# One of the last weighed one-hots made by GpSimd, and three up-projection groups left for after the coefficients

## The chip, the cores and the metric

The kernel runs on one Trainium2 chip, on 8 cores that work alone: each takes two of the sixteen batch elements ("batches" 0 and 1 from here on) and all of the weights. The metric is the device time of one execution in microseconds, which is that of the slowest core. Engines are named as the profile names them: PE is TensorE, DVE is VectorE, ACT is ScalarE, POOL is GpSimd, SP is SyncE (here only a DMA queue).

## The reference, cut to what matters

A gated cross-attention block is followed by a product-key feed-forward layer. The change lies in the second:

```python
def _L0_ffn_ref(x, Wq, keys, e_down, e_up):          # B, T, D = 2, 128, 256
    q = (x @ Wq).reshape(b, t, H, 2, DK)             # H, K, DK = 4, 8, 64; NK = 128
    s1, i1 = top_k(einsum('bthd,hkd->bthk', q[..., 0, :], keys[:, :, 0, :]), K)
    s2, i2 = top_k(einsum('bthd,hkd->bthk', q[..., 1, :], keys[:, :, 1, :]), K)
    all_scores = (s1[..., :, None] + s2[..., None, :]).reshape(b, t, H, K * K)
    final_scores, pk_idx = top_k(all_scores, K)      # 8 of 64 pairs
    final_indices = take_along_axis(i1 * NK + i2, pk_idx)   # clipped to E = 2048 experts
    hidden = silu(einsum('btd,bthkd->bthk', x, e_down[final_indices]))
    hidden = hidden * relu(final_scores)
    return einsum('bthk,bthkd->btd', hidden, e_up[final_indices])
x = x + tanh(g_xattn[0]) * attention(layernorm(x), ctx_2048, ...)
x = x + tanh(g_ffn[0]) * _L0_ffn_ref(layernorm(x), ...)
```

Each token picks 32 experts (4 heads, 8 each) out of 2048 and weighs them by a score.

## The kernel before, in words

**No gather.** The kernel computes the hidden value of all 2048 experts for all 128 tokens of a batch (`hidden`, PE line 1004, in four quarters of 512 experts; ACT applies silu, line 409, into `hs`), multiplies each by a coefficient that is zero for the experts a token did not pick (DVE line 646), and projects all of them up again (`up_project`, PE line 1035). The projection runs over 16 groups of 128 experts that add up in one PSUM bank. One group is one f32 matmul in the program and two records in the trace.

**The coefficients** come from one-hot matrices. An expert's number is split in two, 16 by 128. For every group of four tokens one small matmul chain (`coefficients`, PE line 1022) multiplies `hot2` (the one-hot of the low number) with `w_hot1` (the one-hot of the high number times the score). The score is an f32 split into three bf16 parts, so `w_hot1` has three parts and each of the 32 token groups needs three matmuls. They come in four quarters `c` = 0 to 3, each of eight token groups, and go to four PSUM banks.

**The one-hots** are made by DVE in two halves of the tokens (`one_hots`): per batch two comparisons for `hot1` (line 618), then per half one comparison for `hot2` (line 628) and three multiplications for the parts of `w_hot1` (`weighed`, line 285, parts 0, 1 and 2; for batch 1 they are stored in the bytes of `probs`). Quarters 0 and 1 need the first half, quarters 2 and 3 the second. After the second half DVE multiplies the coefficients into `hs` (`activations`, line 646).

**Order and waits.** Each engine runs a list written out by hand; nothing reorders it. What holds an engine are semaphores. `hot1_made` counts the `hot1` comparisons (4 in all), `hots_ready` the finished halves (3 and 4 are those of batch 1), `coef_filled` the quarters of coefficients, `act_ready` the activation steps. PE's list at its end is: hidden values of batch 1, 14 groups of batch 0's up-projection, the four quarters of batch 1's coefficients, the last two groups of batch 0, then 16 groups of batch 1. The groups of batch 0 wait for nothing that is made late, so they are the work PE does while DVE makes the one-hots. POOL's list holds a few memsets and four times `rstd` (line 330), one column each; it ends with that of the second layer norm of batch 1. SP's and ACT's queues have no transfer between the load of the weights and the store of the first output.

Of the kernel before, what the change touches and what calls it, by code (L numbers as in the profile page):

```python
# [17 lines left out]
B = BATCHES // NCORES  # L18
# [48 lines left out]
NI1 = E // NK  # L67
# [13 lines left out]
def program(nc, x, ctx_t, wq, wk, wv, wo, fwq, keys_t, down_t, up, small_in, c_max, c_near, c_base, c_iota, out):  # L81
    st = ExitStack()
    with st:
# [6 lines left out]
        def sem(name):  # L90
            return st.enter_context(nc.semaphore(name))
# [163 lines left out]
        sims_ready = sem("sims_ready")  # L255
        hot1_made = sem("hot1_made")
        hots_ready = sem("hots_ready")
        h_filled = sem("h_filled")
        hs_ready = sem("hs_ready")
        coef_filled = sem("coef_filled")  # L260
# [5 lines left out]
        def paired(values, half, n):  # L266

            v = values[:, NG // 2 * half:NG // 2 * (half + 1)].rearrange("p (q e) -> p q e", e=2)
            return v.unsqueeze(2).broadcast_to([128, NG // 4, n, 2])

        def numbers(iota, n):

            return iota.rearrange("p (n e) -> p n e", e=2).unsqueeze(1).broadcast_to([128, NG // 4, n, 2])
# [8 lines left out]
        def weighed(engine, b, half, part):  # L282

            qs = slice(NG // 4 * half, NG // 4 * (half + 1))
            return engine.tensor_tensor(w_hot1[b][:, part, qs], hot1[b][:, qs], paired(w_parts[b][:, part, :], half, 4 * NI1), ALU.mult)  # L285
# [30 lines left out]
        @block.gpsimd  # L316
        def _(pool):
            pool.memset(half_neg[:, :], -0.5).then_inc(pool_cleared, 1)
            pool.memset(v_near[:, :, :, :, :], 1.0).then_inc(pool_cleared, 1)
            pool.memset(v_far[:, :, :, :, :], 0.0).then_inc(pool_cleared, 1)  # L320
            pool.wait_ge(pool_cleared, 2)
            pool.memset(v_near[0:KB, :, 0, :, :], 0.0).then_inc(v_set, 1)
            pool.wait_ge(pool_cleared, 3)
            pool.wait_ge(v_set, 1)
            for i in range(len(FAR)):
                pool.memset(v_far[QB * i:QB * i + QB, :, :, i, D:D + 1], 1.0).then_inc(v_set, 1)

            def norm(b, var_sem, var_eps, rstd, rstd_sem):
                pool.wait_ge(var_sem, b + 1)
                pool.tensor_tensor(rstd[b][:, :], var_eps[b][:, :], half_neg[:, :], ALU.pow).then_inc(rstd_sem, 1)  # L330

            pool.wait_ge(v_set, 3)
            norm(0, var_ready, var_eps, rstd, rstd_ready)
            norm(1, var_ready, var_eps, rstd, rstd_ready)
            norm(0, var2_ready, var_eps2, rstd2, rstd2_ready)
            norm(1, var2_ready, var_eps2, rstd2, rstd2_ready)

        @block.scalar
        def _(act):
# [114 lines left out]
        def _(dve):  # L454
# [71 lines left out]
            def att_residual(b):  # L526
                dve.wait_ge(wo_done, b + 1)
                v.scalar_tensor_tensor(out=x_in[b][:, :], in0=att_ps[b][:, 0:HID], scalar=gates[:, 0:1], in1=x_in[b][:, :],
                                       op0=ALU.mult, op1=ALU.add).then_inc(x2_ready, 1)
# [5 lines left out]
            def ffn_norm(b):  # L535
                dve.wait_ge(rstd2_ready, b + 1)
                norm_apply(x_in[b], mv2[b], rstd2[b], xn2[b], xn2_ready)
# [75 lines left out]
            def one_hots(b):  # L613
                if b == 0:
                    dve.wait_ge(iota_loaded, 16)
                halves = [slice(NG // 4 * half, NG // 4 * (half + 1)) for half in range(2)]
                for half, qs in enumerate(halves):
                    v.tensor_tensor(hot1[b][:, qs], numbers(iota1, 4 * NI1), paired(ib[:, 0, :], half, 4 * NI1),  # L618
                                    ALU.is_equal).then_inc(hot1_made, 1)
                if b == 0:  # L620
                    att_normalise(1, 0)
                    dve.wait_ge(hot1_made, 1)
                    weighed(v, 0, 0, 0)
                    att_normalise(1, 1)
                for half, qs in enumerate(halves):
                    if b == 0 and half == 1:
                        ffn_norm(1)
                    v.tensor_tensor(hot2[b][:, qs], numbers(iota2, NK), paired(ib[:, 1, :], half, NK), ALU.is_equal)  # L628
                    dve.wait_ge(hot1_made, 2 * b + half + 1)
                    for part in range(1 if b == 0 else 0, 3):  # L630
                        last = weighed(v, b, half, part)
                    last.then_inc(hots_ready, 1)
                    if b == 0 and half == 0:
                        att_residual(1)
                        ffn_stats(1)
                        dve.wait_ge(hot1_made, 2)
                        weighed(v, 0, 1, 0)
# [70 lines left out]
        def _(pe):  # L708
# [300 lines left out]
            def coefficients(b, cs=range(4)):  # L1009

                for c in cs:
                    if c % 2 == 0:
                        pe.wait_ge(hots_ready, 2 * b + c // 2 + 1)
                    if b and c >= 2:
                        pe.wait_ge(sims_ready, 4 * B)
                    elif b or c >= 2:
                        pe.wait_ge(act_ready, c + 3 if b else c - 1)
                    to = coef_ps[b][c].rearrange("p (g n) -> p g n", g=8)
                    for gi in range(8):
                        gg = 8 * c + gi  # L1020
                        for part in range(3):
                            last = nc.tensor.matmul(to[:, gi, :], hot2[b][:, gg // 2, :, gg % 2], w_hot1[b][:, part, gg // 2, :, gg % 2],  # L1022
                                                    start=(part == 0), stop=(part == 2))
                    last.then_inc(coef_filled, 1)

            def up_project(b, groups=range(NI1)):
                if b == 0 and 0 in groups:
                    pe.wait_ge(up_loaded, 16)
                    pe.wait_ge(sims_ready, 4 * B)
                if b == 0:  # L1030
                    pe.wait_ge(act_ready, 4)
                else:
                    pe.wait_ge(act_ready, 8 if groups[-1] < NI1 // 2 else 10)
                for a in groups:
                    last = nc.tensor.matmul(up_ps[b][:, 0:HID], hs[b][:, a, :], up_sb[:, a, :], start=(a == 0), stop=(a == NI1 - 1))  # L1035
                if NI1 - 1 in groups:
                    last.then_inc(up_done, 1)
# [67 lines left out]
            hidden(1, 1)  # L1105
            hidden(1, 2)
            hidden(1, 3)
            up_project(0, range(NI1 - 2))
            coefficients(1)
            up_project(0, range(NI1 - 2, NI1))  # L1110
            up_project(1, range(NI1 // 2))
            up_project(1, range(NI1 // 2, NI1))

# [104 lines left out]
```

## Time and profile before

| | us |
|---|---|
| three runs: median (lowest to highest) | 98.55 (97.96 to 99.22) |
| the profiled execution | 98.61 |
| its span on the slowest core (core 4) | 96.8 |
| spans of the eight cores | 94.2 to 96.8 |

| engine, core 4 | busy us | share of the span |
|---|---|---|
| PE | 90.4 | 93% |
| DVE | 62.9 | 65% |
| ACT | 30.0 | 31% |
| POOL | 6.2 | 6% |

The profiled execution took 98.61 us by the same clock as the runs; its trace spans 96.8 us from the first to the last instruction of the slowest core, so 1.8 us lie outside of the span. Times in the rows count from the span's start. PE stands for matmuls, PEld for the loads of their weights, which overlap.

### The profile page before, as it was taken

What the parts mean: (1) busy time and instruction counts of PE and PEld (TensorE: products, weight loads), DVE (VectorE), ACT (ScalarE), POOL (GpSimd) and SP (SyncE); (2) the same over time, 40 slices, a digit from 0 to 9 for tenths busy, and PEclk for the clock granted to TensorE, in tenths of its full rate; (3) what the DMA queues carried; (4) which work ended last, traced back from release to release, by engine and by line L of the source; (5) the groups of instructions that cost most, each with busy time, mean ns of one, the idle gap of its engine ahead of it and who ended that gap; (6) DMA issues with size and microseconds to landing.
All of it is one profiled execution on the core that took longest, in us unless ns stands there. A gap on an engine that the chain in (4) does not pass through costs nothing.

```text
span 96.8 us, 2993 instructions; the slowest of 8 cores (94.2 to 96.8 us)
## 1 busy us (share of the span) xinstructions
PE 90.4 (93%) x1304; PEld 74.4 (77%) x1304; DVE 62.9 (65%) x213; ACT 30.0 (31%) x66; POOL 6.2 (6%) x14
## 2 busy tenths in 40 slices
PE   6749999999999999999999999999999999699990
PEld 2127977676787876976768999998999988598860
DVE  0223355993024559979999596796999999992001
ACT  0520030067942311371896654336124200000000
POOL 7720020000000020000000000300000000000000
PEclk9999999999999999999999999999999999999999
DMA  0999940000007998990000000000000000001001
GB/s 21 201 238 244 324 162 7 0 0 7 7 0 237 298 257 285 343 317 14 0 7 3 7 0 0 0 7 0 0 10 0 0 0 0 0 7 54 0 0 54
DMA packets 5037, 7.53 MB, mean 78 GB/s; under 512 B 480, under 2 KB 3904, under 8 KB 4768
## 3 DMA queue, kind: packets, MB, share of 16 engines
q1 hardware_dynamic: 4304, 6.55, 22.5%
q10 hardware_dynamic: 720, 0.79, 3.1%
q8 instruction: 10, 0.16, 0.7%
q14 instruction: 3, 0.02, 0.1%
HBM read 7.08 MB, written 0.26 MB: 76 GB/s over the span
## 4 chain that ended last, share of the span: by engine, by line
PE 72%; DVE 19%; DMA 3%; issue 1%; ACT 1%; POOL 1%; POOLq 0%
PE banks L713 39%; PE banks L1035 8%; PE banks L1004 8%; PE banks L969 4%; DMA x_in<-x 3%; DVE probs L285 3%; PE banks L1022 3%; DVE hots L628 2%; DVE top_i L555 2%; PE banks L985 2%; PE banks L950 2%; PE banks L768 2%; PE banks L933 2%; DVE top_s L546 2%; DVE hots L618 1%; DVE hs L646 1%
## 5 line engine op out<-in xcount | busy, mean ns | idle before, releaser
L1004 PE MATMUL banks<-xn_t,down_sb 128*128 128x128 f32 x128 | 15.5, 277 | 0.0
L1004 PEld LDWEIGHTS banks<-xn_t,down_sb 128*128 128x128 f32 x128 | 14.8, 192 | 0.2 <-issue 0.2
L1035 PE MATMUL banks<-up_sb,hs 128*128 128x256 f32 x64 | 14.2, 381 | 0.0
L1035 PEld LDWEIGHTS banks<-up_sb,hs 128*128 128x128 f32 x64 | 12.0, 190 | 1.5
L373 ACT ACTIVATE probs<-banks 128x512 f32<-128x512 f32 x16 | 8.4, 601 | 3.4 <-PE banks L713 3.4
L409 ACT ACTIVATE hs<-banks 128x512 f32<-128x512 f32 x8 | 4.8, 595 | 9.3 <-PE banks L1004 9.2
L713 PE MATMUL banks<-q_op,k_op 32*32 32x128 f32 (+1 forms) x224 | 7.4, 284 | 0.0
L495 DVE TENSOR_REDUCE m_neg<-banks 128x4 f32<-128x640 f32 x8 | 6.5, 813 | 0.0
L486 DVE TENSOR_TENSOR q_op<-banks,small 128x512 f32<-128x512 f32 x4 | 2.8, 691 | 5.7 <-PE banks L713 5.7
L713 PEld LDWEIGHTS banks<-k_op,q_op 32*128 32x128 f32 x128 | 5.1, 186 | 1.7 <-issue 1.7
L713 PE MATMUL banks<-k_op,q_op 32*128 32x160 f32 (+2 forms) x128 | 6.3, 295 | 0.0
L713 PEld LDWEIGHTS banks<-q_op,k_op 32*32 32x32 f32 (+1 forms) x224 | 5.4, 138 | 1.1 <-ACT probs L373 0.2
L768 PE MATMUL banks<-const-bfloat16-1.0 128*128 128x512 bf16 x12 | 5.5, 629 | 0.8 <-PEq L1204 0.8
L330 POOL TENSOR_TENSOR rstd<-var_eps,half_neg 128x1 f32<-128x1 f32 x4 | 2.6, 645 | 55.5 <-DVE var_eps L471 55.5
L646 DVE TENSOR_TENSOR hs<-banks,hs 128x512 f32<-128x512 f32 (+1 forms) x10 | 5.2, 572 | 0.2 <-PE banks L1022 0.2
L651 DVE SCALAR_TENSOR_TENSOR x_in<-banks,gates,x_in 128x256 f32<-128x256 f32 x2 | 1.0, 479 | 6.4 <-PE banks L1035 6.4
L713 PE MATMUL banks<-probs,v_near 128*32 128x128 f32 x128 | 5.1, 276 | 0.0
L628 DVE TENSOR_TENSOR hots<-iotas,ib 128x2048 bf16<-128x2048 bf16 x4 | 4.9, 1218 | 0.0
L469 DVE BATCH_NORM_STATS2 stats<-x_in 128x6 f32<-128x256 f32 x4 | 1.7, 424 | 4.2 <-DMA x_in<-x 4.1
L546 DVE MAX8 top_s<-sims 128x8 f32<-128x128 f32 x16 | 3.3, 278 | 1.6 <-ACT sims L403 1.6
L555 DVE FIND_INDEX8 top_i<-top_s,sims 128x8 uint32<-128x128 f32 x16 | 4.3, 281 | 0.0
L1022 PE MATMUL banks<-probs,hots 128*128 128x64 bf16 x96 | 3.2, 193 | 1.0 <-DVE probs L285 1.0
(104 smaller groups left out, 150.2 us busy)
## 6 DMA issues: line engine op xcount, KB each, us to landing
down_sb<-down_t SPq DMA_DIRECT2D x1, 2048.0 KB, 11.0
up_sb<-up SPq DMA_DIRECT2D x1, 2048.0 KB, 17.1
fwq_sb<-fwq SPq DMA_DIRECT2D x1, 512.0 KB, 6.7
ctx_sb<-ctx_t ACTq DMA_DIRECT2D x2, 128.0 KB, 5.8
x_in<-x SPq DMA_DIRECT2D x2, 128.0 KB, 5.6
wq_sb<-wq ACTq DMA_DIRECT2D x1, 256.0 KB, 5.2
wq_sb<-wq SPq DMA_DIRECT2D x1, 256.0 KB, 6.9
wo_sb<-wo SPq DMA_DIRECT2D x1, 256.0 KB, 6.0
```

The costliest lines, as they stand in the source:

```text
L373: nc.scalar.activation(probs[:, kv, :], banks[:, near_bank[b][kv // 2] + kv % 2, :], ACT.Exp).then_inc(near_exp, 1)
L409: nc.scalar.activation(hs[b][:, 4 * c:4 * c + 4, :].rearrange("p a t -> p (a t)"), banks[:, 4 + c % 2, :], ACT.Silu).then_inc(hs_ready, 1)
L495: v.tensor_reduce(m_neg[b][:, kv, 2:4], src[:, :, MAX_AT[2]:MAX_AT[4]].rearrange("p g (n k) -> p g n k", n=2), AX_X, ALU.max, negate=True) ...
L546: best[half].append(mark(v.max(top_s[b][:, half, h], sims[b][:, half, h])))
L555: last = v.max_index(top_i[:, half, h], top_s[b][:, half, h], sims[b][:, half, h])
L628: v.tensor_tensor(hot2[b][:, qs], numbers(iota2, NK), paired(ib[:, 1, :], half, NK), ALU.is_equal)
L646: v.tensor_tensor(h, coef_ps[b][c].rearrange("p (g j a) -> p a j g", j=4, a=NI1)[:, first:end], h, ALU.mult).then_inc(act_ready, 1)
L713: return nc.tensor.matmul(out, lhs, rhs, start=start, stop=stop, skip_group_check=True)
L768: nc.tensor.matmul(to, one.broadcast_to([128, 128]), one.broadcast_to([128, 512]), start=True, stop=True)
L1004: last = nc.tensor.matmul(banks[:, 4 + c % 2, i * T:(i + 1) * T], down_sb[:, k, a * NK:(a + 1) * NK], xn2_t[b][:, k, :], start=(k == 0), s ...
L1022: last = nc.tensor.matmul(to[:, gi, :], hot2[b][:, gg // 2, :, gg % 2], w_hot1[b][:, part, gg // 2, :, gg % 2], start=(part == 0), stop=(p ...
L1035: last = nc.tensor.matmul(up_ps[b][:, 0:HID], hs[b][:, a, :], up_sb[:, a, :], start=(a == 0), stop=(a == NI1 - 1))
```

## The change

POOL's list gets one more step at its end: it waits until all four `hot1` comparisons are done and then makes part 2 of `w_hot1` for the second half of batch 1. DVE's list loses that multiplication. A new semaphore `last_weighed` tells PE that POOL's part is there; quarter 2 of batch 1's coefficients waits for it beside `hots_ready`. PE's list is also reordered: 12 groups of batch 0's up-projection, quarters 0 and 1 of the coefficients, one group, quarters 2 and 3, three groups.

```diff
--- before.py
+++ after.py
@@ -255,6 +255,7 @@
         sims_ready = sem("sims_ready")
         hot1_made = sem("hot1_made")
         hots_ready = sem("hots_ready")
+        last_weighed = sem("last_weighed")
         h_filled = sem("h_filled")
         hs_ready = sem("hs_ready")
         coef_filled = sem("coef_filled")
@@ -334,6 +335,8 @@
             norm(1, var_ready, var_eps, rstd, rstd_ready)
             norm(0, var2_ready, var_eps2, rstd2, rstd2_ready)
             norm(1, var2_ready, var_eps2, rstd2, rstd2_ready)
+            pool.wait_ge(hot1_made, 2 * B)
+            weighed(pool, 1, 1, 2).then_inc(last_weighed, 1)
 
         @block.scalar
         def _(act):
@@ -627,7 +630,7 @@
                         ffn_norm(1)
                     v.tensor_tensor(hot2[b][:, qs], numbers(iota2, NK), paired(ib[:, 1, :], half, NK), ALU.is_equal)
                     dve.wait_ge(hot1_made, 2 * b + half + 1)
-                    for part in range(1 if b == 0 else 0, 3):
+                    for part in range(1 if b == 0 else 0, 2 if (b, half) == (1, 1) else 3):
                         last = weighed(v, b, half, part)
                     last.then_inc(hots_ready, 1)
                     if b == 0 and half == 0:
@@ -1011,6 +1014,8 @@
                 for c in cs:
                     if c % 2 == 0:
                         pe.wait_ge(hots_ready, 2 * b + c // 2 + 1)
+                    if (b, c) == (1, 2):
+                        pe.wait_ge(last_weighed, 1)
                     if b and c >= 2:
                         pe.wait_ge(sims_ready, 4 * B)
                     elif b or c >= 2:
@@ -1105,9 +1110,11 @@
             hidden(1, 1)
             hidden(1, 2)
             hidden(1, 3)
-            up_project(0, range(NI1 - 2))
-            coefficients(1)
-            up_project(0, range(NI1 - 2, NI1))
+            up_project(0, range(NI1 - 4))
+            coefficients(1, (0, 1))
+            up_project(0, (NI1 - 4,))
+            coefficients(1, (2, 3))
+            up_project(0, range(NI1 - 3, NI1))
             up_project(1, range(NI1 // 2))
             up_project(1, range(NI1 // 2, NI1))
```

In the order of the instructions this shows at two places. The first is the end of PE's list, from the up-projection of batch 0 on. L1035 (now L1040) is the up-projection, L1022 (now L1027) the coefficients; `hs0` and `hs1` are the hidden values of batch 0 and 1, and x11 with the row ahead of it makes twelve groups. Before:

```order
L1035 MATMUL banks<-up_sb,hs0 128x256 [waits act_ready,sims_ready,up_loaded]
L1035 MATMUL banks<-up_sb,hs0 128x256 x13
L1022 MATMUL banks<-probs,hots1 128x64 [waits act_ready,hots_ready]
L1022 MATMUL banks<-probs,hots1 128x64 x23
L1022 MATMUL banks<-probs,hots1 128x64 [waits act_ready]
L1022 MATMUL banks<-probs,hots1 128x64 x23
L1022 MATMUL banks<-probs,hots1 128x64 [waits sims_ready,hots_ready]
L1022 MATMUL banks<-probs,hots1 128x64 x23
L1022 MATMUL banks<-probs,hots1 128x64 [waits sims_ready]
L1022 MATMUL banks<-probs,hots1 128x64 x23
L1035 MATMUL banks<-up_sb,hs0 128x256 [waits act_ready]
L1035 MATMUL banks<-up_sb,hs0 128x256
```

The same place of the changed kernel:

```order
L1040 MATMUL banks<-up_sb,hs0 128x256 [waits act_ready,sims_ready,up_loaded]
L1040 MATMUL banks<-up_sb,hs0 128x256 x11
L1027 MATMUL banks<-probs,hots1 128x64 [waits act_ready,hots_ready]
L1027 MATMUL banks<-probs,hots1 128x64 x23
L1027 MATMUL banks<-probs,hots1 128x64 [waits act_ready]
L1027 MATMUL banks<-probs,hots1 128x64 x23
L1040 MATMUL banks<-up_sb,hs0 128x256 [waits act_ready]
L1027 MATMUL banks<-probs,hots1 128x64 [waits sims_ready,last_weighed,hots_ready]
L1027 MATMUL banks<-probs,hots1 128x64 x23
L1027 MATMUL banks<-probs,hots1 128x64 [waits sims_ready]
L1027 MATMUL banks<-probs,hots1 128x64 x23
L1040 MATMUL banks<-up_sb,hs0 128x256 [waits act_ready]
```

One group stands between the two pairs of quarters, three instead of two stand behind them, and the third quarter has the new wait.

The second place is the end of POOL's list in the changed kernel, where only the last row is new:

```order
L331 TENSOR_TENSOR rstd<-var_eps,half_neg 128x1 [waits var_ready,v_set]
L331 TENSOR_TENSOR rstd<-var_eps,half_neg 128x1 [waits var_ready]
L331 TENSOR_TENSOR rstd_0<-var_eps_0,half_neg 128x1 [waits var2_ready]
L331 TENSOR_TENSOR rstd_1<-var_eps_1,half_neg 128x1 [waits var2_ready]
L286 TENSOR_TENSOR probs<-hots,w_parts 128x1024 [waits hot1_made]
```

The multiplication stands behind all that POOL did before, waits for the `hot1` comparisons alone, and nothing is queued behind it.

## Rows read from the trace of the kernel before

**Rows 1.** The page: the span, PE's busy time, and PE by 40 slices.
```profile
span 96.8 us, 2993 instructions; the slowest of 8 cores (94.2 to 96.8 us)
PE 90.4 (93%) x1304; PEld 74.4 (77%) x1304; DVE 62.9 (65%) x213; ACT 30.0 (31%) x66; POOL 6.2 (6%) x14
...
PE   6749999999999999999999999999999999699990
```

**Rows 2.** The chain that ended last, core 4: start, us, what.
```profile
83.36 1.29 DVE probs L285 x2
...
84.70 1.63 PE banks L1022 x48
86.33 7.87 PE banks L1035 x36
```

**Rows 3.** Timeline of PE, core 4: start, duration, line, tiles, records, idle before.
```profile
76.07 6.21 PE L1035 MATMUL banks<-up_sb,hs 128*128 128x256 f32 x28
82.11 1.62 PE L1022 MATMUL banks<-probs,hots 128*128 128x64 bf16 x48
84.70 1.63 PE L1022 MATMUL banks<-probs,hots 128*128 128x64 bf16 x48 [0.97 <-DVE probs L285]
```

**Rows 4.** Timeline of DVE, core 4, the same columns.
```profile
77.47 1.29 DVE L618 TENSOR_TENSOR hots<-iotas,ib 128x1024 bf16<-128x1024 bf16 x2
78.68 1.22 DVE L628 TENSOR_TENSOR hots<-iotas,ib 128x2048 bf16<-128x2048 bf16 x1
79.81 1.89 DVE L285 TENSOR_TENSOR probs<-hots,w_parts 128x1024 bf16<-128x1024 bf16 x3
81.62 1.22 DVE L628 TENSOR_TENSOR hots<-iotas,ib 128x2048 bf16<-128x2048 bf16 x1
```

**Rows 5.** Timeline of all engines, core 4, window 84.5 to 88.
```profile
83.96 0.68 DVE L285 TENSOR_TENSOR probs<-hots,w_parts 128x1024 bf16<-128x1024 bf16 x1
84.56 1.61 DVE L646 TENSOR_TENSOR hs<-banks,hs 128x512 f32<-128x512 f32 x3
...
86.36 1.09 DVE L646 TENSOR_TENSOR hs<-banks,hs 128x256 f32<-128x256 f32 x3 [0.19 <-PE banks L1022]
```

**Rows 6.** POOL's groups by line, core 4: count, busy us, mean ns.
```profile
L319 POOL MEMSET v_near<- 128x2048 f32 x1 | 1.8, 1799 | 0.0
L320 POOL MEMSET v_far<- 128x1024 f32 x1 | 0.9, 946 | 0.0
```

**Rows 7.** Timeline of POOL, core 4: `rstd` of batch 0 and 1, second norm.
```profile
35.71 0.55 POOL L330 TENSOR_TENSOR rstd<-var_eps,half_neg 128x1 f32<-128x1 f32 x1 [21.56 <-DVE var_eps L471]
61.50 0.93 POOL L330 TENSOR_TENSOR rstd<-var_eps,half_neg 128x1 f32<-128x1 f32 x1 [25.25 <-DVE var_eps L471]
```

**Rows 8.** Timeline of DVE, core 4, beside those two.
```profile
35.47 0.15 DVE L471 TENSOR_SCALAR var_eps<-mv 128x1 f32<-128x1 f32 x1
...
36.29 0.42 DVE L474 TENSOR_SCALAR xn<-x_in,mv,rstd 128x256 f32<-128x256 f32 x1 [0.66 <-POOL rstd L330]
...
61.34 0.68 DVE L285 TENSOR_TENSOR first_weighed<-hots,w_parts 128x1024 bf16<-128x1024 bf16 x1
```

**Rows 9.** L330 on core 7: min/median/max ns, first and last start.
```profile
L330 POOL TENSOR_TENSOR rstd<-var_eps,half_neg x4: 547/553/927, 4.5 to 58.9; 128x1 f32<-128x1 f32 x4
```

**Rows 10.** PE's longest idle time on core 4, and on core 0.
```profile
6.27 0.66 PE L777 MATMUL banks<-small,xn 128*128 128x128 f32 x2 [1.93 <-DVE xn L474]
...
7.26 0.44 PE L777 MATMUL banks<-small,xn 128*128 128x128 f32 x2 [2.92 <-DMA small<-small_in]
```

**Rows 11.** Windows of core 0: us, PE busy (records), granted clock, DMA, GB/s.
```profile
8.00:9.00 1.00, 1.00 (x6) 0.64 0.98 271
9.00:10.00 1.00, 1.00 (x6) 0.50 1.04 288
10.00:11.00 1.00, 1.00 (x7) 0.50 1.04 290
11.00:12.00 1.00, 1.00 (x8) 0.65 1.03 376
```

## The prediction

> **What bounds the kernel now.** I read the page first. PE is busy for 90.4 of 96.8 us, and its slices read 9 nearly everywhere from the fourth on, except for a 6 in slice 35, around 83 us [rows 1]. So only two things can shorten the run: less work on PE, which this change does not bring, or less idle time on PE. The chain of waits tells where that idle time is decided [rows 2]: DVE's multiplications at L285 run until PE starts the last 48 coefficient records at 84.70, and from there PE is never released by anything else, 1.63 us of coefficients and 7.87 us of up-projection until 94.2. I call 84.70 the gate. PE's timeline shows the same from its side: 28 up-projection records (14 groups) from 76.07, the first 48 coefficient records from 82.11, then 0.97 us of idle time ahead of the gate that DVE ends [rows 3]. DVE's timeline shows ten two-input operations without a gap from 77.47 on [rows 4, 5]: two comparisons for `hot1`, then twice a comparison for `hot2` and three multiplications. The last of them starts at 83.96, takes 0.68 us and ends at 84.64; PE starts 0.06 us later.
>
> **The change, part by part.** (1) *One multiplication leaves DVE.* The last starts at 83.96 and its follower at 84.56 [rows 5], so each costs DVE 0.60 us. DVE's part of the second half is then done at 84.04 instead of 84.64. If nothing else moved, the gate would open at 84.10.
>
> (2) *One group moves from before the gate to behind it* (three groups instead of two). Behind the gate PE has no idle time, so this costs its full length. 36 records take 7.87 us [rows 2], 0.219 each, so two records cost 0.44 us. It is a cost, since before the gate PE has idle time anyway: the 24 records of twelve groups, at (82.11 - 76.07) / 28 = 0.216 us, end at 81.25 [rows 3]; PE then waits until about 81.76 for the first half, which DVE ends at 79.81 + 1.89 = 81.70 [rows 4] and which was hidden before by the two groups; it does 48 records (1.62 us), the one group (0.43), and is at 83.81 before a gate of 84.10. The wait for the first half costs nothing as long as the gate is later than that.
>
> (3) *The activations* of quarter 3 start when its coefficients are filled, 1.63 us behind the gate. The first takes some 0.4 us before batch 1's projection can start (three take 1.09 us [rows 5]); it is covered by the three groups of batch 0 (1.3 us), as it was by two. I cost it at nothing. If two groups were its only cover, 0.88 us would still do.
>
> (4) *POOL's new multiplication, by itself.* The trace has none of that size. From below: POOL writes 2048 columns in 1.80 us and 1024 in 0.95 us [rows 6], 0.83 ns a column, and its two-input operation on one column takes 0.55 us [rows 7]; one pass of 1024 columns on top of that gives 0.55 + 0.85 = 1.40 us. From above: two reads and a write one after the other, three passes, 3.10 us. I take two passes, 0.55 + 1.70 = 2.25 us, since both inputs have to be read and POOL's writes can run beside its reads. The Trainium skill, "GPSIMD Engine Reference", section "Elementwise — side-by-side cycle accounting", gives 4497 ns for a two-input operation of 2048 f32 columns; half of it is an estimate of 2.25 us, by which the sum below stays as it is. The operation may start when the fourth count of `hot1_made` comes, at 77.47 + 1.29 = 78.76 [rows 4]. Undisturbed it would be done near 81.1, and even at 3.10 us near 82.0, two microseconds before the gate.
>
> (5) *POOL beside DVE.* This is the term that decides. In the trace the same operation on POOL, one column by one column, takes 0.55 us while DVE runs nothing (DVE's L471 is over at 35.62 and its next starts at 36.29) and 0.93 us when it meets one of DVE's multiplications at L285 [rows 7, 8]. That one runs from 61.34 to 62.02, POOL's from 61.50 to 62.43: it ends 0.41 us behind DVE's, as if all but its first 0.14 us had waited for DVE to finish. It is no accident of core 4: core 7 has the same 927 ns against a median of 553 [rows 9]. A read of one column found no room in more than 0.3 us of DVE's stream. After 78.76 DVE runs nothing but such operations until 84.04, so POOL is either held until then, or it gets in between two of them and DVE waits instead. Held to the end, POOL is done at 84.04 + 2.25 - 0.14 = 86.15. Let in first, at the end of the `hot2` comparison (78.68 + 1.22 = 79.90), it delays DVE's remaining 4.14 us by the same 2.11 us, to 86.15 again. Either way the gate opens at 86.21 instead of 84.70, 1.51 us later.
>
> The Trainium skill, "SBUF — State Buffer", section "Who interferes with whom", speaks against this change: a DVE instruction with two SBUF inputs contends with a GpSimd instruction that reads SBUF, and the one that issues first has the shared port for the whole instruction. By that rule the time is the 100.6 below, and without it 98.4; the 0.93 us agrees with it.
>
> **The sum.** 1.51 us for the gate and 0.44 us for the moved group give +1.95 us. Made against the profiled execution of 98.61 us this is 100.56; that execution lies 0.06 us above the median of the three runs (98.55), so I forecast 100.5 us. With POOL's operation at 1.40 and 3.10 us the sum is +1.1 and +2.8 us, 99.7 and 101.4. The term below nothing is rival A.
>
> **Rivals.** *A: the two engines do not get in each other's way here.* POOL's operation lasts over many short reads, of which some may slip through at the borders of DVE's operations, and if these and the pauses sufficed, POOL would be done before 84.04. Then the gate is 84.10: -0.60 + 0.44 = -0.16 us, 98.4 us. For it speaks that 5.3 us of room lie between 78.76 and 84.04 for 2.25 us of work; against it, the one meeting that the trace has. The point from which it decides: POOL's end before 84.04 while DVE's multiplications keep their 0.68 us.
>
> *B: partial overlap.* DVE's multiplications take 0.68 us and start every 0.60 us [rows 5], so each has a border where one drains and the next begins, and no row shows whether POOL can read there. If it can, and DVE is delayed for only half of POOL's 2.11 us, the gate opens about 1.05 us later than 84.10. The sum is +1.05 - 0.60 + 0.44 = +0.9 us, 99.4 us.
>
> *C: forecast, and PE's clock falls in the longer wait.* In the forecast PE is idle for 0.5 and 2.4 us (POOL last), or 2.6 and 0.3 us (POOL first) ahead of the gate, against 0.97 us now. At the start of the program core 4's PE idles for 1.93 us and keeps the full clock; core 0's idles for 2.92 us, and then four slices of 1 us with PE fully busy were granted 0.64, 0.50, 0.50 and 0.65 [rows 10, 11], which is the level of 1.2 GHz for about 3 us instead of 2.4 GHz. The clock was lost after the longer idle time and not after the shorter, and the new one lies between. It would cost 0.36 + 0.5 + 0.5 + 0.35 = 1.7 us on a core that meets it, 102.2 us if that is the slowest.
>
> *D: POOL's step does not matter because it is not what PE waits for*, even held: this needs POOL to be done within 0.1 us after DVE, so a duration of 0.3 us, which is under the 0.55 us that it takes for one column. I give it nothing.
>
> **How the numbers follow.** Forecast 0.47 (100.5, its own range 99.7 to 101.4), A 0.27 (98.4), B 0.12 (99.4), C 0.14 (102.2). The three runs before differ by 1.3 us, so each case has some 0.4 us around it. Two in ten may be left out: the upper half of C and of what lies under A's own value. The range is 98.1 to 102.0. A measurement of this kernel can tell about 2% from no change, 1.97 us, so the border is 100.52: the forecast sits on it. I put half of its 0.47 and nearly all of C above it: slower 0.37. Faster by over 2% has no mechanism, 0.01. Within 2% 0.62.
>
> **What would show it.** In the changed kernel's trace: DVE's row of multiplications for the second half has two of them; POOL's new row is at least 1.4 us long. Step 5 is right if POOL's row ends behind 85.5, or if one of DVE's operations between 78.7 and 84 stands at 2 us or more instead of 0.68 or 1.22, and wrong if POOL's row ends before 84 with DVE's durations unchanged. The term of 2.25 us can be read from POOL's row or from DVE's stretched one. Step 2 is right if PE is idle near 81.3 and again ahead of the gate, and if 38 up-projection records follow without a gap. C shows as a granted clock under 1.0 around 85 to 90 on some core. A price of POOL's operation above 3.1 us, or a clock lost on the slowest core, would carry the time over the range.

## The result and the profile after

The changed kernel takes 101.03 us, the median of 21 executions (99.06 to 102.48), against 98.86 us (97.41 to 109.48, 21 executions) for the kernel before. The ratio of the comparison is 1.0161, with a 95% interval of 1.0121 to 1.0201, or about +1.6 us. It is smaller than the +2.2 us between the medians because the comparison leaves out executions that ran markedly longer than the fastest or with one die behind (12 of the changed kernel's 21, many of them through the change itself), just as the counts of lost clocks below leave out those over 105 us, in which some cores, of the kernel before too, were granted only 0.82 to 0.89 of the full clock. The nine executions that remain in the ratio are not free of the effect that is shown below: in eight of them the slowest core had lost its clock for a while. So the ratio does not give the price of the gate by itself; the rows do. By them the change makes the kernel slower, by about 1.5 us on a core that keeps its clock, and by 2.7 us on one that loses it. Over all 21 executions the 106 cores that kept their clock span 96.7 us on average, and the 62 that lost it 98.2.

First a core that kept its clock, core 7 of the changed kernel; the timeline of DVE, start and duration in us. It answers to [rows 4, 5]:

```profile
77.24 1.22 DVE L631 TENSOR_TENSOR hots<-iotas,ib 128x2048 bf16<-128x2048 bf16 x1
78.37 3.59 DVE L286 TENSOR_TENSOR probs<-hots,w_parts 128x1024 bf16<-128x1024 bf16 x3
81.88 1.21 DVE L631 TENSOR_TENSOR hots<-iotas,ib 128x2048 bf16<-128x2048 bf16 x1
83.02 1.28 DVE L286 TENSOR_TENSOR probs<-hots,w_parts 128x1024 bf16<-128x1024 bf16 x2
```

The first half's three multiplications take 3.59 us where they took 1.89. The second half has two of them. A narrower window splits the three: the first alone takes 2.38 us instead of 0.68.

```profile
78.37 2.38 DVE L286 TENSOR_TENSOR probs<-hots,w_parts 128x1024 bf16<-128x1024 bf16 x1
```

POOL's timeline on the same core has the reason:

```profile
77.40 2.81 POOL L286 TENSOR_TENSOR probs<-hots,w_parts 128x1024 bf16<-128x1024 bf16 x1 [16.41 <-DVE hots L621]
```

POOL is released at 77.40, while DVE's `hot2` comparison is running, which ends at 77.24 + 1.22 = 78.46. POOL ends at 80.21, 1.75 us behind that. DVE's multiplication, whose turn came at 78.37, ends 0.54 us behind POOL. POOL first waits for DVE, then DVE waits for POOL. All eight cores show this, with 2.81 us for POOL's row and 3.58 or 3.59 us for DVE's.

PE's timeline of the same core, to be read against [rows 3]:

```profile
74.64 5.35 PE L1040 MATMUL banks<-up_sb,hs 128*128 128x256 f32 x24
82.02 1.63 PE L1027 MATMUL banks<-probs,hots 128*128 128x64 bf16 x48 [2.03 <-DVE probs L286]
83.48 0.67 PE L1040 MATMUL banks<-up_sb,hs 128*128 128x256 f32 x2
84.36 1.62 PE L1027 MATMUL banks<-probs,hots 128*128 128x64 bf16 x48 [0.20 <-DVE probs L286]
85.82 8.45 PE L1040 MATMUL banks<-up_sb,hs 128*128 128x256 f32 x38
```

The last of them was in the same timeline of the kernel before, core 4, with two records less:

```profile
86.17 8.01 PE L1035 MATMUL banks<-up_sb,hs 128*128 128x256 f32 x36
```

From the start of the up-projection to the gate are 84.36 - 74.64 = 9.72 us; before the change they were 84.70 - 76.07 = 8.63 [rows 3]. From the gate to PE's end are 85.82 + 8.45 - 84.36 = 9.91 us; before, 86.17 + 8.01 - 84.70 = 9.48. These are +1.09 and +0.43, +1.52 us together. The longest wait is no longer the one ahead of the gate (0.97 us) but 2.03 us for the first half.

Then a core that lost its clock at the end of that wait, core 5. PE's timeline:

```profile
81.96 2.73 PE L1027 MATMUL banks<-probs,hots 128*128 128x64 bf16 x48 [2.03 <-DVE probs L286]
84.50 1.13 PE L1040 MATMUL banks<-up_sb,hs 128*128 128x256 f32 x2
85.46 1.62 PE L1027 MATMUL banks<-probs,hots 128*128 128x64 bf16 x48
86.92 8.44 PE L1040 MATMUL banks<-up_sb,hs 128*128 128x256 f32 x38
```

and its windows (us, PE busy (records), granted clock, DMA share, GB/s):

```profile
80.00:82.00 2.00, 0.04 (x2) 1.00 0.00 0
82.00:84.00 2.00, 2.00 (x39) 0.50 0.00 0
84.00:86.00 2.00, 2.00 (x33) 0.64 0.04 8
86.00:88.00 2.00, 2.00 (x41) 1.00 0.00 0
```

The same 48 records take 2.73 us instead of 1.63, at a granted clock of 0.50, the level of 1.2 GHz. From the first coefficients to PE's end core 5 takes 95.36 - 81.96 = 13.40 us and core 7 94.27 - 82.02 = 12.25: the clock costs 1.15 us. The second wait is gone on core 5, since DVE catches up while PE is slow. In this execution cores 3, 4, 5 and 6 were granted 0.79 on average between 80 and 88 us, the other four 1.00. The clock need not fall at the very end of the wait: on core 3 the first 48 records still take 1.69 us, and the slow ones are the next 48.

```profile
81.59 1.69 PE L1027 MATMUL banks<-probs,hots 128*128 128x64 bf16 x48 [2.03 <-DVE probs L286]
84.08 2.63 PE L1027 MATMUL banks<-probs,hots 128*128 128x64 bf16 x48
```

From there to PE's end cores 3, 4 and 6 take the same 13.4 us as core 5.

Over the 21 executions with 8 cores each, 62 of 168 cores (37 in 100) show a mean clock under 0.99, and in 20 of the 21 the slowest core is one of these. In the runs of the kernel before that were taken beside the experiments, on four chips, such cores are 15 of 120, 10 of 80, 20 of 176 and 6 of 32 (11 to 19 in 100), and some lose it at the program's start, as [rows 11] show.

### The profile page after: what moved, and what is told of

Read it like the earlier page. It is cut to its first block, busy times and chain, and to the rows that moved or that the text cites. A ratio compares the mean times of both kernels' runs of the same rounds, so it can differ in the third digit from the quotient of the medians.

```text
span 98.0 us, 2993 instructions; the slowest of 8 cores (95.9 to 98.0 us)
## 1 busy us (share of the span) xinstructions
PE 90.5 (92%) x1304; PEld 74.9 (76%) x1304; DVE 64.2 (65%) x212; ACT 30.1 (31%) x66; POOL 9.0 (9%) x15
## 4 chain that ended last, share of the span: by engine, by line
PE 74%; DVE 17%; DMA 5%; ACT 1%; issue 1%; SPq 0%
PE banks L716 38%; PE banks L1040 9%; PE banks L1007 7%; PE banks L1027 6%; DMA small<-small_in 5%; PE banks L972 4%; DVE probs L286 4%; DVE top_i L558 2%; PE banks L988 2%; PE banks L953 2%; PE banks L936 2%; DVE top_s L549 2%; DVE hots L621 1%; DVE hs L649 1%; DVE hots L631 1%; PE banks L771 1%
## 5 line engine op out<-in xcount | busy, mean ns | idle before, releaser
L1040 PE MATMUL banks<-up_sb,hs 128*128 128x256 f32 x64 | 14.9, 389 | 0.0
L1040 PEld LDWEIGHTS banks<-up_sb,hs 128*128 128x128 f32 x64 | 12.2, 194 | 1.5
L1027 PEld LDWEIGHTS banks<-probs,hots 128*128 128x128 bf16 x96 | 4.2, 114 | 2.8 <-DVE probs L286 2.4
L1027 PE MATMUL banks<-probs,hots 128*128 128x64 bf16 x96 | 4.3, 217 | 2.0 <-DVE probs L286 2.0
L771 PE MATMUL banks<-const-bfloat16-1.0 128*128 128x512 bf16 x12 | 4.5, 528 | 0.8 <-PEq L1211 0.8
L286 DVE TENSOR_TENSOR probs<-hots,w_parts 128x1024 bf16<-128x1024 bf16 x5 | 4.9, 1020 | 0.0
L286 POOL TENSOR_TENSOR probs<-hots,w_parts 128x1024 bf16<-128x1024 bf16 x1 | 2.8, 2809 | 16.4 <-DVE hots L621 16.4
```

Of the source, the lines that this page charges most:

```text
L771: nc.tensor.matmul(to, one.broadcast_to([128, 128]), one.broadcast_to([128, 512]), start=True, stop=True)
```

## The experiments

My theory: POOL's reads and the reads of DVE's two-input operations shut each other out for whole operations, which moves the gate; the moved group costs its length; and the longer wait makes PE lose its clock on some cores. Rivals: the order of the groups is at fault; POOL's operation is only slow, or collides by writing; clocks are lost by chance.

**The order alone.**

```diff
 # the kernel before, with
-            up_project(0, range(NI1 - 2))
-            coefficients(1)
-            up_project(0, range(NI1 - 2, NI1))
+            up_project(0, range(NI1 - 4))
+            coefficients(1, (0, 1))
+            up_project(0, (NI1 - 4,))
+            coefficients(1, (2, 3))
+            up_project(0, range(NI1 - 3, NI1))
```

> Only the new order of PE (12 groups, quarters 0 and 1, one group, quarters 2 and 3, three groups); DVE makes all one-hots, POOL none. Theory: DVE's list is the gate and does not move, so the only price is the one group behind the gate, +0.44 us, about 99.0 against 98.6, with idle times of PE of about 0.5 and 0.9 us, neither long enough to lose the clock; all of DVE's multiplications at 0.68 us. Rival: the order itself costs the clock or more than one group, +1 us or more, and POOL's part is innocent.

Measured: 98.50 us, ratio 1.0034 (0.9981 to 1.0087). PE on core 1:

```profile
74.24 5.35 PE L1035 MATMUL banks<-up_sb,hs 128*128 128x256 f32 x24
79.93 1.62 PE L1022 MATMUL banks<-probs,hots 128*128 128x64 bf16 x48 [0.34 <-DVE probs L285]
82.87 1.63 PE L1022 MATMUL banks<-probs,hots 128*128 128x64 bf16 x48 [0.80 <-DVE probs L285]
84.34 8.44 PE L1035 MATMUL banks<-up_sb,hs 128*128 128x256 f32 x38
```

The gate is 82.87 - 74.24 = 8.63 us behind the start of the up-projection, as before the change, and 9.91 us follow, as after it. So the order is the 0.43 us and nothing else: 13 of 80 cores show a lost clock, about as many as in the kernel before. In the times 0.43 us is too little to be told from nothing.

**POOL alone.**

```diff
 # the changed kernel, with
-            up_project(0, range(NI1 - 4))
-            coefficients(1, (0, 1))
-            up_project(0, (NI1 - 4,))
-            coefficients(1, (2, 3))
-            up_project(0, range(NI1 - 3, NI1))
+            up_project(0, range(NI1 - 2))
+            coefficients(1)
+            up_project(0, range(NI1 - 2, NI1))
```

> Only POOL's multiplication, PE's order as before the change (14 groups, all four quarters, two groups). Theory: POOL gets in at the end of the first half's hot2 comparison and holds DVE's next multiplication for 1.7 us; DVE's halves are done 1.7 and 1.1 us later than before. PE is idle for about 1.3 us ahead of the first half and 0.7 ahead of the second, the gate comes 1.1 us later: about 99.7 us. The idle time is no longer than 1.35 us, so no core should lose its clock at this place; the changed kernel, with 2.03 us of idle time, lost it on four of its eight cores. Rival: the clock falls here as well, on several cores, and the time is 101 as for the whole change.

Measured: 99.16 us, ratio 1.012 (1.0031 to 1.0208). PE on core 1:

```profile
73.36 6.21 PE L1040 MATMUL banks<-up_sb,hs 128*128 128x256 f32 x28
80.74 1.63 PE L1027 MATMUL banks<-probs,hots 128*128 128x64 bf16 x48 [1.17 <-DVE probs L286]
83.08 1.63 PE L1027 MATMUL banks<-probs,hots 128*128 128x64 bf16 x48 [0.72 <-DVE probs L286]
84.55 8.01 PE L1040 MATMUL banks<-up_sb,hs 128*128 128x256 f32 x36
```

The gate is at 9.72 us, the changed kernel's value, and DVE's three multiplications take the same 3.59 us. So POOL's part is the 1.09 us. The wait is 1.17 us, and 2 of 32 cores show a lost clock.

**POOL later, when DVE is done with its one-hots.**

```diff
 # the changed kernel, with
-            pool.wait_ge(hot1_made, 2 * B)
+            pool.wait_ge(hots_ready, 2 * B)
```

> The changed kernel, but POOL waits until DVE has made all of its own one-hots (hots_ready 4) before it multiplies. Theory: beside DVE's activations, which read one input from PSUM and one from SBUF, POOL is not held, so its row shows what its operation takes by itself: 1.8 to 1.9 us (the 2.81 us of the changed kernel less the 1 us that it stood behind the hot2 comparison). DVE's multiplications are all 0.68 us, its halves are done at 81.7 and 84.0, the gate opens 1.9 us behind, +1.3 us against before, and with the moved group +1.8 us: 100.4 us and more where PE, idle for 2.2 us, loses its clock. Rival: the operation takes 2.81 us by itself, DVE was not what held it: +2.7 us; or DVE's activations are slowed by it too.

Measured: a median of 102.5 us of five executions, 100.93 us of the three under 105 us; the comparison gave no ratio. What tells is the trace, core 1, POOL and then DVE:

```profile
82.60 1.90 POOL L286 TENSOR_TENSOR probs<-hots,w_parts 128x1024 bf16<-128x1024 bf16 x1 [21.69 <-DVE probs L286]
```

```profile
78.30 1.89 DVE L286 TENSOR_TENSOR probs<-hots,w_parts 128x1024 bf16<-128x1024 bf16 x3
80.10 1.22 DVE L631 TENSOR_TENSOR hots<-iotas,ib 128x2048 bf16<-128x2048 bf16 x1
81.24 1.28 DVE L286 TENSOR_TENSOR probs<-hots,w_parts 128x1024 bf16<-128x1024 bf16 x2
82.44 1.28 DVE L649 TENSOR_TENSOR hs<-banks,hs 128x512 f32<-128x512 f32 x2
```

PE's timeline on the same core:

```profile
84.60 2.19 PE L1027 MATMUL banks<-probs,hots 128*128 128x64 bf16 x48 [2.22 <-issue]
```

POOL's operation takes 1.90 us by itself, and DVE's multiplications are back at 1.89 for three. The two activations at 82.44, which read one input from PSUM and one from SBUF, run beside POOL and keep their length (1.28 us for two, as in [rows 5] with 0.60 and 0.68). So the 2.81 us were 1.9 us and a wait, and what shuts the two engines out is something that DVE's one-hot operations have and its activations lack. That it is the second SBUF input is the reading that fits; the two kinds also differ in their type (bf16 against f32) and in their tiles, which no run here varies by themselves. Sharing a tile is not needed: in [rows 7, 8] POOL's `rstd`, which has no tile in common with DVE's multiplication, was held by it. PE waited 2.22 us here, and 17 of 24 cores show a lost clock. The small number of executions leaves the time open.

**POOL only writes.**

```diff
-            weighed(pool, 1, 1, 2).then_inc(last_weighed, 1)
+            pool.memset(w_hot1[1][:, 2, NG // 4:NG // 2], 0.0).then_inc(last_weighed, 1)
```

> The changed kernel, but POOL fills its part of the one-hots with zeros instead of multiplying: it writes the same 1024 columns and reads nothing (the third part of those weights is left out of the result). Theory: the two engines only collide in reading, so POOL takes its 0.9 us, DVE's multiplications stay at 0.68 us, the gate opens at 84.1 and the time is 0.16 us under before, 98.4 us. Rival: any access of POOL to these tiles holds DVE, and one of DVE's rows grows by about 0.9 us, time about 99.2 us.

Measured: ratio 0.9945 (0.9875 to 1.0015), a median of 103.48 us of ten executions and of 97.56 us of the five under 105 us. POOL, then DVE, then PE, core 1:

```profile
76.14 0.96 POOL L339 MEMSET probs<- 128x1024 bf16 x1 [16.39 <-DVE hots L621]
```

```profile
77.14 1.88 DVE L286 TENSOR_TENSOR probs<-hots,w_parts 128x1024 bf16<-128x1024 bf16 x3
```

```profile
73.41 5.35 PE L1040 MATMUL banks<-up_sb,hs 128*128 128x256 f32 x24
81.42 1.63 PE L1027 MATMUL banks<-probs,hots 128*128 128x64 bf16 x48 [0.21 <-DVE probs L286]
```

Neither engine is held: 0.96 us beside a `hot2` comparison, and 1.88 us for three. It is what the change would bring if the engines did not collide: PE reaches the gate 81.42 - 73.41 = 8.01 us behind the start of the up-projection, 0.62 less than before, of which the moved group takes 0.43 back.

**POOL reads one input.**

```diff
-            weighed(pool, 1, 1, 2).then_inc(last_weighed, 1)
+            pool.tensor_copy(w_hot1[1][:, 2, NG // 4:NG // 2], hot1[1][:, NG // 4:NG // 2]).then_inc(last_weighed, 1)
```

> The changed kernel, but POOL copies its hot1 half into its part instead of multiplying it with the scores: one input instead of two (the weighing of the third part is left out of the result). Theory: it is held behind DVE's hot2 comparison like the multiplication, then DVE's next multiplication is held for as long as POOL reads, about 0.9 us (one pass at 0.83 ns a column) instead of 1.7; the second half is done 0.3 us later than before and the time is about +0.7 us, 99.3 us. Rival: one input of POOL leaves room for DVE, and DVE is not held at all (98.4 us); or the hold does not depend on what POOL reads, and is again 1.7 us (100.1 us).

Measured: 99.90 us, the median of four, ratio 1.0159 (1.0029 to 1.029). POOL, then DVE, then PE, core 1:

```profile
77.86 1.97 POOL L339 COPY probs<-hots 128x1024 bf16<-128x1024 bf16 x1 [16.39 <-DVE hots L621]
```

```profile
77.71 1.22 DVE L631 TENSOR_TENSOR hots<-iotas,ib 128x2048 bf16<-128x2048 bf16 x1
78.84 2.73 DVE L286 TENSOR_TENSOR probs<-hots,w_parts 128x1024 bf16<-128x1024 bf16 x3
```

```profile
75.11 5.35 PE L1040 MATMUL banks<-up_sb,hs 128*128 128x256 f32 x24
83.97 1.63 PE L1027 MATMUL banks<-probs,hots 128*128 128x64 bf16 x48 [0.20 <-DVE probs L286]
```

DVE is held for 2.73 - 1.89 = 0.84 us by one input, and for 3.59 - 1.89 = 1.70 by two: 0.82 and 0.83 ns a column and input. The hold grows with what POOL reads: nothing for the memset, one measure for one input, two for two. The gate is 83.97 - 75.11 = 8.86 us behind the up-projection's start, 0.23 us later than before, and with 0.43 us for the group that is +0.66; the interval of the ratio holds this but is wide, and by itself it would also allow the whole 1.5 us.

**Dummy work in PE's long wait.**

```diff
             up_project(0, range(NI1 - 4))
+            pe.wait_ge(hs_ready, 4 * B)
+            keep_warm(4, banks[:, 4, :])
             coefficients(1, (0, 1))
```

> The changed kernel, and ahead of quarters 0 and 1 PE does four dummy bf16 matmuls of 512 columns into a PSUM bank that is free by then (some 1.7 us of the 2.03 us that it is idle there). Theory: the idle time is what costs some cores their clock, so all cores read 1.00 between 80 and 90 us, DVE's and POOL's rows stay as in the changed kernel (one multiplication of 2.38 us), and the time is that of the changed kernel's undisturbed cores: 1.1 us (gate) + 0.44 us (group) over before, about 100.1 us instead of 101.0. Rival: the clock is lost by chance, as in other disturbed runs, and falls on as many cores as before, time 101.0.

> The changed kernel with four dummy matmuls ahead of quarters 0 and 1 once more, on another chip, for more executions. Theory: clocks are lost on about as many cores as in the kernel before (12 to 20 in 100, those of the program's start), not on 37 in 100 as in the changed kernel; median near 99.6. Rival: the first six executions were lucky, and it is 37 in 100 and 101 us again.

Measured: 99.40 us, ratio 1.0106 (1.0025 to 1.0187), and on the other chip 99.71 us, ratio 1.0197 (1.0118 to 1.0277). PE on core 1 of the first:

```profile
79.32 1.03 PE L771 MATMUL banks<-const-bfloat16-1.0 128*128 128x512 bf16 x4
81.52 1.63 PE L1027 MATMUL banks<-probs,hots 128*128 128x64 bf16 x48 [1.17 <-DVE probs L286]
83.86 1.62 PE L1027 MATMUL banks<-probs,hots 128*128 128x64 bf16 x48 [0.20 <-DVE probs L286]
```

The four take 1.03 us, not the 1.7 I had counted, and 1.17 us of wait remain. That is enough: 6 of 48 and 5 of 48 cores show a lost clock, 11 in 100 together, against 37 in 100 without the dummies, and the slowest core is one of these in 2 of 12 executions instead of 20 of 21; in the first profile all eight cores were granted 1.00 from 80 to 88 us, and the one that lost its clock did so at the start. DVE's and POOL's rows are those of the changed kernel. With the gate unchanged and more work for PE, the medians are lower, 99.4 and 99.7 against 101.0, but on other chips, where the kernel before stood at 98.20 and 97.90 against 98.86. So the clock is lost by this wait, as the counts show. By the medians it costs the changed kernel between 0.4 and 1 us (2.2 us over the kernel before, against 1.2 and 1.8); that size is rough, and the two ratios, 1.0106 and 1.0197, lie on both sides of the changed kernel's 1.0161 and show no gain.

**A group in the gap instead.** Since PE has 0.97 us of idle time before the gate, one group could go there, and POOL is not needed:

```diff
 # the kernel before, with
-            coefficients(1)
-            up_project(0, range(NI1 - 2, NI1))
+            coefficients(1, (0, 1))
+            up_project(0, (NI1 - 2,))
+            coefficients(1, (2, 3))
+            up_project(0, (NI1 - 1,))
```

> No work on POOL; PE's order is 14 groups, quarters 0 and 1, one group, quarters 2 and 3, one group: one of the two groups that stood behind the gate fills PE's 0.97 us of idle time ahead of it. Theory: the gate stays (DVE), PE has 0.44 us less behind it, and the single group that is left there (0.44 us) covers the first activation of quarter 3 (about 0.4 us) but for less than 0.1 us: -0.4 us, 98.2 us. Rival: the activation shows once its cover is halved, and nothing is gained (98.6 us).

> The same kernel as in the earlier run of this name (no work on POOL; 14 groups, quarters 0 and 1, one group, quarters 2 and 3, one group), for more rounds, since two of its six executions were disturbed by something that also disturbed those of the kernel before. Theory: one group less behind the gate, -0.3 to -0.4 us, 98.0 where before is at 98.3. Rival: no difference.

Measured: a median of 99.20 us of six without a ratio, then 98.33 us, ratio 1.004 (0.9992 to 1.0087). The expectation failed, and its rival held. Core 4 of the second run, PE, then the waits of its weight loads:

```profile
74.86 6.21 PE L1035 MATMUL banks<-up_sb,hs 128*128 128x256 f32 x28
83.50 1.62 PE L1022 MATMUL banks<-probs,hots 128*128 128x64 bf16 x48 [0.46 <-DVE probs L285]
84.96 7.85 PE L1035 MATMUL banks<-up_sb,hs 128*128 128x256 f32 x34
```

```profile
PEld banks L1035 <- DVE hs L646: 0.4, 1, 0.4
```

The gate stays (8.64 us), but 34 records take 7.85 us where 36 took 8.01. Two records less should have saved 0.44; 0.28 us came back as a wait for DVE's activation of quarter 3, which the single group no longer covers. PE's rows leave -0.17 us, and the times show no gain.

**Ten instead of eight dummy matmuls at the start,** with that group in the gap, and without:

```diff
-            keep_warm(8)
+            keep_warm(10)
             transpose_xn(0)
```

> The kernel with one group in the gap, and ten instead of eight dummy matmuls at the start of PE's list, where PE is idle for 1.2 to 2.9 us until the first layer norm and the first weights are there. Two more take some 0.4 to 0.9 us of that idle time. Theory: of the core executions in which the kernel before shows a lost clock (some 15 to 19 in 100) most lose it after this idle time, and with it shortened fewer do; undisturbed cores stay as they are; median 0.3 us under the kernel without it. Rival: the share of lost clocks stays at 15 in 100 and the time at that of the kernel without it.

> The kernel before with ten instead of eight dummy matmuls at the start of PE's list and nothing else. Theory: the shorter idle time at the start keeps PE at its full pace on more cores, and the whole difference of the kernel with both edits against the one with the group in the gap alone (97.4 against 98.3) comes from here: 97.5 us, about 0.6 us under before, lost clocks on fewer than 10 in 100 core executions. Rival: the difference was noise, and this is the time of the kernel before.

> The kernel with one group in the gap and ten dummy matmuls at the start once more, on the same chip as the kernel with the ten alone. Theory: the group in the gap is worth no more than 0.2 us by PE's rows (its last 34 records take 7.85 us where 36 took 8.01), since the activation of quarter 3 shows behind the single group that is left; so 97.3 against 97.5 us, under before by about 0.7 us. Rival: the group in the gap costs something that the rows do not show, and the ten alone are faster.

Measured: with the group 97.36 us, ratio 0.9964 (0.9924 to 1.0004); then the ten alone 97.83 us, ratio 0.9893 (0.9798 to 0.9988), and with the group on the same chip 97.53 us, ratio 0.9883 (0.9774 to 0.9991). These last two ratios rest on two executions of the kernel before. PE after its first wait, core 4 of the kernel with eight and the group in the gap:

```profile
5.99 0.66 PE L777 MATMUL banks<-small,xn 128*128 128x128 f32 x2 [1.65 <-DVE xn L474]
6.44 1.91 PE L768 MATMUL banks<-const-bfloat16-1.0 128*128 128x512 bf16 x4
8.15 1.92 PE L713 MATMUL banks<-ctx_sb,wq_sb 128*128 128x128 f32 x8
```

and core 4 with ten:

```profile
6.02 0.41 PE L777 MATMUL banks<-small,xn 128*128 128x128 f32 x2 [0.82 <-DVE xn L474]
6.26 1.03 PE L768 MATMUL banks<-const-bfloat16-1.0 128*128 128x512 bf16 x4
7.14 1.05 PE L713 MATMUL banks<-ctx_sb,wq_sb 128*128 128x128 f32 x8
```

The four later dummies take 1.91 us on six of eight cores with eight at the start; with ten they take 1.03 us on six, six and eight of eight in the three profiles (and 1.07 us on one more core of the second). The pace shows later: with eight, the two cores at 1.03 us reach the up-projection at 73.2 and 73.5 us, the other six at 74.2 to 74.9. So the gain, a few tenths of a microsecond, may well come from there; the group in the gap is not told from nothing (97.53 against 97.83). The share of cores with a lost clock is lower, as expected: 7 of 96, 3 of 40 and 1 of 40 (6 in 100), against 51 of 408 (12 in 100) in the kernel before; the numbers are small. How much of the gain is the pace and how much the clock was not separated. The medians of these kernels lie over 3 us below that of the changed one, on other chips, and their ratios to the kernel before at 0.4% to 1.2% under 1, with intervals that reach 1 or nearly so.

## Why the prediction was right, and where its steps missed

The time, 101.03 us, lies in the range and above the kernel before, as forecast (100.5), but not every step held. The forecast sat on the border of 2%: the medians differ by 2.2%, the comparison says 1.6% (1.2% to 2.0%), within 2%, to which I had given 0.62.

- *What bounds the kernel*: right. In every experiment the time followed the gate and the work behind it.
- *Step 1*, DVE saves 0.60 us: right, seen as 0.62 us where POOL only writes.
- *Step 2*, the moved group: 0.44 forecast, 0.43 measured in the order alone.
- *Step 3*, the activation is covered: right for three groups. Its side remark, that two groups are enough, agrees with [rows 2], where two groups stood behind the gate and PE did not wait; the experiment adds that one is not, by 0.28 us, which my expectation for it had put under 0.1.
- *Step 4*, POOL's own time: 2.25 us forecast, 1.90 measured. The two passes at 0.83 ns a column were right (1.70 us); the 0.55 us on top was not. It is what `rstd`'s operation takes on one column, and I took it for a fixed price of every two-input operation. For the multiplication some 0.2 us is left. The estimate from the Trainium skill, "GPSIMD Engine Reference", section "Elementwise — side-by-side cycle accounting", was 2.25 us as well, and the measurement decides.
- *Step 5*, the collision: right in kind. Of the two orders that I left open, it is POOL that gets in, at the end of the `hot2` comparison, on all eight cores, although DVE's next operation is already due. The hold was 1.70 us instead of 2.11; this is the mis-sized term of the sum. The gate moved by 1.09 us (1.70 - 0.62) instead of 1.51. What the Trainium skill says in "SBUF — State Buffer", section "Who interferes with whom", the runs bear out in three points: two SBUF inputs of DVE collide with POOL's reads (3.59 against 1.89 us), not with its writes (1.88), and a DVE operation with one SBUF input does not collide (1.28 for two). The hold lasted 1.70 us of an operation that takes 1.90 by itself, a little less than the whole instruction.
- *The sum*: +1.95 us forecast, +1.52 in the rows of a core that kept its clock. On the 98.55 us from which I started that alone would be 100.1 us.
- *Rivals A and B*: fell. DVE's multiplication does not slip in between POOL's reads; it is held for 1.70 us, all the time that POOL reads.
- *Rival C*, the lost clock: I gave it 0.14 as a case apart. It is part of the ordinary behaviour of the changed kernel. The wait was 2.03 us where C had 2.6, and it hits four of eight cores in the profile; since the slowest of eight counts, it reaches 20 of 21 executions. Its price was 1.15 us on such a core, not 1.7. One premise of C was misread: that core 4 keeps its full clock after 1.93 us of idle time is what the granted clock says, but its matmuls ran at about half pace there, as the last section shows.
- *Luck*: the median of 101.03 is near the forecast partly by luck. 98.55 + 1.52 is 100.07; the median of the kernel before, over 21 executions instead of three, is 0.31 us higher; the 0.65 us that are left I put down to the clock, which lies within the 0.4 to 1 us above. In the forecast a hold that was sized 0.4 us too long stood in for part of a clock that I left out of the sum.

## What to carry to other kernels

Work moved from DVE to POOL, if POOL reads SBUF in it, is only moved if DVE does nothing with two SBUF inputs meanwhile; look at what DVE runs beside the new operation, not at how idle POOL is, and charge the full reading time of POOL to DVE (here 1.7 us to save 0.6). A wait that gets longer on PE has a second price, its clock, which falls on some cores only and is paid by the slowest of them; read the longest wait, not their sum (with POOL alone, 1.17 and 0.72 us, 1.89 together, left 2 of 32 cores with a lost clock; 2.03 us in one, with 0.20 behind it, left 62 of 168). Before filling a gap with work from behind it, ask what that work was hiding.

## What the runs showed of the hardware

- POOL's reading of one bf16 input holds DVE for 0.82 ns a column (0.84 us for 1024), and of two inputs for 0.83 ns a column and input (1.70 us), as if they were read one after the other. It writes an f32 column of its memsets in as long, 0.83 ns [rows 6].
- After PE's idle time at the start, the same four dummy matmuls take 1.91 us on some cores and 1.03 us on others, and the eight f32 matmuls behind them 1.92 and 1.05, in the rows quoted for the ten dummies. On core 4 of the kernel before, first its timeline and then its windows:

```profile
6.72 1.92 PE L768 MATMUL banks<-const-bfloat16-1.0 128*128 128x512 bf16 x4
```

```profile
8.00:12.00 4.00, 4.00 (x19) 3.91 (x18) 1.72 (x6) 0.00 (x0) 0.00 (x0) 1.00 1.04 296
```

The granted clock (third number from the end) reads 1.00 and the pace is about half. What separates the two was not tried, but for the number of dummies ahead of the idle time.
- A longest wait of 1.17 us in the last quarter of the program goes with 2 of 32 cores with a lost clock (POOL alone) and 11 of 96 (with the dummies), one of 2.03 us with 62 of 168, one of 2.22 us with 17 of 24; each number holds the cores that lost it at the start too, and the runs are from several chips.
